# Moving early work between engines in a fused conditioning, mixture-of-experts and low-rank kernel

## What was changed

The bias one-hot row is computed between the first selection's product and its sum; the one-hot rows of groups 1 to 7 come after that. Its small input table is loaded by ScalarE's queue instead of GpSimd's. The remainders of experts 0 and 1 are made by VectorE instead of GpSimd. GpSimd casts group 1's activations instead of ScalarE. The Silu table is loaded by a small dummy activation earlier, the casts of experts 0 and 1 and the split of group 1 stand earlier in their engines' orders, Exp stands one place earlier, and one sum is written in another element order.

```diff
 # GpSimd
-            pool.dma_start(pick[:, :], pick_in).then_inc(s("pick_in"), 16)
...
+            shared_x_hi(0)
             pool.tensor_copy(sw2h[:, :, :].rearrange("p a b -> p (a b)"), sw2st[0:SC, :]).then_inc(s("sw_hi"), 1)
-            for e in range(POOL_WEIGHTS):
-                pool.wait_ge(s("rw_hi"), e + 1)
-                for raw, hi, lo in ((w13raw, w13h, w13l), (w2raw, w2h, w2l)):
-                    ins = pool.tensor_tensor(lo[:, e, :], raw[:, e, :], hi[:, e, :].bitcast(F32), ALU.subtract)
-                ins.then_inc(s("rw_split_pool"), 1)
+            shared_x_hi(1)
 # ScalarE
             act.dma_start(front[:, :], front_in).then_inc(s("front_in"), 16)
+            act.dma_start(pick[:, :], pick_in).then_inc(s("pick_in"), 16)
...
+            act.wait_ge(s("bias_ready"), 1)
+            act.activation(spare[:, :], bias[:, 0:1], ACT.Silu).then_inc(s("bias_ready"), 1)
             keep_xT(GROUPS - 1)
...
+            act.wait_ge(s("sw_split"), KC)
+            act.wait_ge(s("xt_ready"), TILES)
+            act.wait_ge(s("bias_ready"), 2)
+            routed_weight_hi(0)
             act.wait_ge(kept_early, 16 * (GROUPS - 2))
             shared_silu(0, 0)
             keep_raw(1)
-            shared_x_hi(1)
+            routed_weight_hi(1)
             shared_h_hi(0, 0, first=True)
             shared_silu(0, 1)
             act.wait_ge(s("sw_split"), KC + 1)
-            act.wait_ge(s("xt_ready"), TILES)
-            routed_weight_hi(0)
             shared_h_hi(0, 1)
             shared_silu(0, 2)
-            routed_weight_hi(1)
-            shared_h_hi(0, 2)
             act.wait_ge(s("m_sub"), 1)
             act.activation(r2[:, :, :], r1[:, :, :], ACT.Exp).then_inc(s("m_exp"), 1)
+            shared_h_hi(0, 2)
 # VectorE
+            one_hot_rows(0, GT)
...
+            weigh_rows(0, GT)
+            dve.wait_ge(s("pick_in"), 16)
+            dve.tensor_scalar(hot_out[:, :], pick[:, 0:BATCH], pick[:, BATCH + CH:BATCH + CH + 1].bitcast(F32),
+                              pick[:, BATCH + CH + 1:].bitcast(F32), ALU.is_equal, ALU.mult).then_inc(s("out_ready"), 1)
+            add_rows(0, GT)
+            one_hot_rows(GT, TILES)
...
             shifted(0)
+            shared_x_lo(1)
+            routed_weight_lo(0)
             hidden_mul(0, 0)
...
             hidden_lo(0, 1)
-            shared_x_lo(1)
+            routed_weight_lo(1)
             nearest(r3[:, :, :])
...
-            link(dve.tensor_tensor(ohb[:, :, :].rearrange("p e t -> p t e"), oh1[:, :, :], oh2[:, :, :], ALU.add))
+            link(dve.tensor_tensor(ohb[:, :, :], oh1[:, :, :].rearrange("p t e -> p e t"), oh2[:, :, :].rearrange("p t e -> p e t"),
+                                   ALU.add))
 # TensorE (WARM is 22)
-            ones(WARM)
+            ones(WARM + WARM // 2)
             pe.wait_ge(s("out_ready"), 1)
...
-            ones(WARM)
+            ones(4)
             condition(0)
...
-            pe.wait_ge(s("rw_split"), E - POOL_WEIGHTS)
-            pe.wait_ge(s("rw_split_pool"), POOL_WEIGHTS)
+            pe.wait_ge(s("rw_split"), E)
```

More of the change, by code:

```diff
@@ L49 @@
 FIRST_LANES = 36
-POOL_WEIGHTS = 2
 POOL_PLACES = 28
@@ L115, in adaln_ffn @@
         scl = at("scl", [P, 1], F32, early)
+        spare = at("spare", [P, 1], F32, early)
         idi = at("idi", [P, BATCH], I32, early)
@@ L267, in adaln_ffn @@
                      "r_equal r_scaled xs_hi xs_split g_done u_done sil_ready h_ready hh_ready hs_split z_done z_added "
-                     "rw_hi rw_split rw_split_pool "
+                     "rw_hi rw_split "
                      "xr_T xr_hi xr_split up_done silr_ready hr_ready hr_T hr_hi hr_split y_done y_kept "
@@ L376, in _, with shared_x_hi @@
                 pool.tensor_copy(sw13h[:, k, :], swst[:, k * 2 * SHARED:(k + 1) * 2 * SHARED]).then_inc(s("sw_hi"), 1)
-            pool.wait_ge(s("xtT_ready"), 2)
-            pool.tensor_copy(x_hi_of(0).rearrange("p a b -> p (a b)"), xT_of(0)[:, :, :].rearrange("p a b -> p (a b)")
-                             ).then_inc(s("xs_hi"), 1)
-            pool.tensor_copy(sw2h[:, :, :].rearrange("p a b -> p (a b)"), sw2st[0:SC, :]).then_inc(s("sw_hi"), 1)
-            for e in range(POOL_WEIGHTS):
-                pool.wait_ge(s("rw_hi"), e + 1)
-                for raw, hi, lo in ((w13raw, w13h, w13l), (w2raw, w2h, w2l)):
-                    ins = pool.tensor_tensor(lo[:, e, :], raw[:, e, :], hi[:, e, :].bitcast(F32), ALU.subtract)
-                ins.then_inc(s("rw_split_pool"), 1)
+            def shared_x_hi(i):
+                pool.wait_ge(s("xtT_ready"), i * 2 + 2)
+                pool.tensor_copy(x_hi_of(i).rearrange("p a b -> p (a b)"), xT_of(i)[:, :, :].rearrange("p a b -> p (a b)")
+                                 ).then_inc(s("xs_hi"), 1)
+            shared_x_hi(0)
+            pool.tensor_copy(sw2h[:, :, :].rearrange("p a b -> p (a b)"), sw2st[0:SC, :]).then_inc(s("sw_hi"), 1)
+            shared_x_hi(1)
             pool.wait_ge(s("r_digits"), 1)
@@ L692, in _, with one_hot_rows, weigh_rows, add_rows @@
             dve.wait_ge(s("front_in"), 16)
[L693 to L698, removed]
+            def one_hot_rows(t0, t1):
+                shape = [P, t1 - t0, E]
+                dve.tensor_tensor(hot[:, t0:t1, :], front[:, t0:t1].unsqueeze(2).broadcast_to(shape),
+                                  front[:, TILES:].bitcast(F32).unsqueeze(1).broadcast_to(shape), ALU.is_equal
+                                  ).then_inc(s("hot_ready"), 1)
+            one_hot_rows(0, GT)
             selected = [0]
-            def select_rows(t0, t1):
+            def weigh_rows(t0, t1):
                 link(dve.tensor_tensor(prod[:, 0:t1 - t0], *picks(t0, t1), ALU.mult))
+            def add_rows(t0, t1):
                 dve.tensor_reduce(wrow[:, t0:t1, :].rearrange("p t j -> p (t j)"),
@@ L721, in _ @@
             dve.wait_ge(s("hot_ready"), 1)
-            select_rows(0, GT)
+            weigh_rows(0, GT)
[4 more added lines that the diff above has]
+            one_hot_rows(GT, TILES)
+            dve.wait_ge(s("hot_ready"), 2)
             def shared_weight_lo(k):
@@ L733, in _ @@
             for i in range(1, GROUPS):
-                select_rows(i * GT, (i + 1) * GT)
+                weigh_rows(i * GT, (i + 1) * GT)
+                add_rows(i * GT, (i + 1) * GT)
             shared_weight_lo(0)
```

## The program it belongs to

```python
# block 0
w = weights[subjects]; b = bias[subjects]                  # per batch row
xt = einsum('bct,bcd->bdt', x, w) + b[:, :, None]          # conditioning
scores = softmax(xt @ gate_w.T); top_w, top_idx = top_k(scores, 2)
for e in range(8):
    h = silu(xt @ w1[e].T) * (xt @ w3[e].T)
    y = y + dense_w[:, e:e + 1] * (h @ w2[e].T)
z = silu(xt @ sw1.T) * (xt @ sw3.T) @ sw2.T                # shared expert
x = x + y + z
# block 1
H = x @ W.T + adapters(x)                                  # by adapter_idx
x = x + ((gelu(q(H) @ w_gating[0]) * (q(H) @ w_gating[1])) @ w_linear)   # q: 8-bit
```

## The kernel as it stood

| what | value |
|---|---|
| time before, median of 3 | 429.93 us (429.85 to 430.27) |
| the profiled execution's own time | 429.1 us |
| its span | 427.3 us |
| TensorE busy | 412.4 us (97%) |
| VectorE, ScalarE, GpSimd busy | 309.2, 249.0, 193.2 us |
| TensorE busy in 0 to 30.9 us (selection, with warm-up products) | 26.20 us |
| TensorE busy in 30.9 to 60 us (shared expert begins) | 25.03 of 29.10 us |
| TensorE busy in 60 to 115 us | 54.23 of 55.00 us |
| TensorE busy in 115 to 427 us | 306.90 of 312.00 us |
| DMA engines' mean share in 0 to 30.9 us | 0.99, 338 GB/s |

### Profiler output for the unedited kernel

One profiled execution on the slowest core, in us unless ns is written; L12 is line 12 of the kernel. 1 busy time (PEld: TensorE's weight loads), 2 busy tenths in 40 slices (PEclk: granted clock), 3 DMA queues, 4 the chain that ended last, 5 costly groups with the idle time before them and its releaser, 6 DMA issues.

```text
span 427.3 us, 8683 instructions
## 1 busy us (share of the span) xinstructions
PE 412.4 (97%) x2954; PEld 331.7 (78%) x2954; DVE 309.2 (72%) x728; ACT 249.0 (58%) x552; POOL 193.2 (45%) x198
## 2 busy tenths in 40 slices
PE   7999789999999999999999999999999999999996
PEld 5567578887889999999999998885665756657553
DVE  5987898997987666666666663759587786777845
ACT  2987544667335665556655654438475494664854
POOL 2404229900544544455445403646575575754020
PEclk9999999999999999999999999999999999999999
DMA  8998300000145554655555622321143232322111
GB/s 250 381 388 297 99 0 2 1 2 0 54 128 179 167 161 144 181 160 158 165 159 176 152 87 74 88 74 51 52 134 95 66 111 74 113 87 61 49 51 50
DMA packets 37290, 50.44 MB, mean 118 GB/s; under 512 B 4504, under 2 KB 30496, under 8 KB 37248
## 3 DMA queue, kind: packets, MB, share of 16 engines
q1 hardware_dynamic: 29600, 31.53, 21.8%
q0 software_dynamic: 6512, 17.71, 15.7%
q10 hardware_dynamic: 1136, 0.65, 0.6%
HBM read 32.18 MB, written 17.69 MB: 117 GB/s over the span
## 4 chain that ended last, share of the span: by engine, by line
PE 81%; ACT 8%; DVE 7%; issue 2%; DMA 2%; POOL 0%; DVEq 0%; ACTq 0%; POOLq 0%
PE bank L1132 16%; PE bank L1134 16%; PE bank L1133 15%; PE bank L1408 13%; PE bank L1423 6%; PE bank L1294 4%; ACT xtr L468 2%; PE bank L1333 2%; PE bank L1332 2%; PE bank L1314 2%; PE bank L1374 2%; ACT xtT L482 2%; PE bank L1222 1%; DVE hsf L761 1%; DMA pick<-in_pick 1%
## 5 line engine op out<-in xcount | busy, mean ns | idle before, releaser
L403 POOL DMA_INDIRECT xg<-kept,perm x71 | 68.1, 959 | 91.2 <-PE bank L1294 54.9
L1408 PE MATMUL bank<-h,wg 128*128 128x512 fp8e4 x256 | 61.6, 380 | 0.2 <-ACT ff L642 0.2
L1132 PE MATMUL bank<-w13h,xgl 128*128 x142 | 48.9, 344 | 0.4 <-issue 0.4
L1408 PEld LDWEIGHTS bank<-h,wg 128*128 128x128 fp8e4 x256 | 22.2, 98 | 33.9 <-ACT ff L642 13.3
L410 POOL DMA_INDIRECT ga<-slots_out,slot x32 | 32.8, 1026 | 33.3 <-SPq L349 17.3
L963 DVE TENSOR_TENSOR hrl<-bank,hrh 128x256 fp32r<-128x256 f32 (+1 forms) x36 | 15.1, 421 | 44.2 <-issue 36.5
L1134 PE MATMUL bank<-w13h,xgh 128*128 x142 | 45.5, 320 | 0.0
L1133 PE MATMUL bank<-w13l,xgh 128*128 x142 | 45.5, 320 | 0.0
L640 ACT ACTIVATE gel<-bank 128x512 bf16<-128x512 f32 x64 | 40.2, 627 | 6.4 <-PE bank L1408 3.2
L410 POOL DMA_INDIRECT gb<-slots_out,slot x32 | 37.7, 1178 | 9.8 <-issue 9.8
L642 ACT ACTIVATE ff<-bank 128x512 bf16<-128x512 f32 x64 | 40.6, 635 | 0.0
(11 more groups left out here) (199 smaller groups left out, 1167.8 us busy)
## 6 DMA issues: line engine op xcount, KB each, us to landing
slots_out<-yr SPq DMA_DIRECT2D x35, 256.0 KB
xres<-in_x SPq DMA_DIRECT2D x7, 512.0 KB, 10.3
kept<-xtr SPq DMA_DIRECT2D x7, 512.0 KB, 7.4
out_x<-fin SPq DMA_DIRECT2D x7, 512.0 KB
w13raw<-in_rw SPq DMA_DIRECT2D x8, 352.0 KB, 4.3
w2raw<-in_rw SPq DMA_DIRECT2D x8, 256.0 KB, 5.6
wgst<-in_wgate SPq DMA_DIRECT2D x16, 128.0 KB
xg<-kept,perm POOLq DMA_INDIRECT x71
```

The source lines that it names most:

```text
L403: pool.indirect_dma_start(out=xg[:, i % 2, j, :], out_offset=None, in_=kept, in_offset=bass.IndirectOffsetOnAxis(perm[:, 2 * i + j:2 * i + ...
L1132: pe.matmul(dst, al, bh, start=first, stop=False, skip_group_check=True)
L1408: ins = pe.matmul(bank[bk][:, :], wg8[:, kk, half, c * P:(c + 1) * P], h8[:, k, kk, :], start=(kk == 0), stop=(kk == KC - 1))
```

## Timing with the edit

Faster: a run takes 1.1% less time than it did.

The changed kernel takes 424.73 us (median of 5 runs, 423.97 to 425.70) against 429.85 us (429.12 to 430.27): ratio 0.9885, with a 95% interval of 0.9863 to 0.9906. The profiled execution took 424.73 us, with a span of 422.9 us (before 429.1 and 427.3).

A forecast was written before the change was run, and what follows sets the result against it. TensorE, busy 412.4 of 427.3 us, was taken to bound the kernel, gaining only from its waits before 60 us. 1.3 + 3.6 = 4.9 us, less perhaps 0.1 for GpSimd's casts: 429.9 - 4.8 = 425.1 us, range 423.6 to 427.4.

The forecast's parts named there:

- the head: Kernel's beginning, up to VectorE's first selected rows: ready about 1.7 us earlier, of which about 1.3 us survive.
- the start of the shared expert: Where TensorE waits for VectorE's halves, 1.4, 1.2 and 1.0 us: nearly all of the 3.6 us goes.
- The second term: Shared expert's start: GpSimd's subtractions move into VectorE's idle time, so nearly all 3.6 us of TensorE's waits go.
- The first term: Kernel's beginning: first product needs only its own one-hot row; selection and ScalarE's copies pace the next groups; 1.3 us gained.
- The way to slower: ScalarE waits for two experts' loads before the first hidden products, GpSimd's second cast slows selection: about 431 us, chance 0.07.

## Looking back

### Why the prediction was right, and where its terms were not

The main cause: GpSimd's subtractions of two experts' weights had been holding up VectorE, and TensorE had been waiting for VectorE. With only these subtractions moved to VectorE, and every other order as before, the kernel took 426.37 us beside 429.18 us, and TensorE's waiting between 30.5 and 52 us fell from 2.83 to 0.05 us. With four such subtractions added on GpSimd to the changed kernel, their results unused, the time rose from 424.73 to 427.59 us. The order of work can't explain either run.

**The total.** Predicted were 425.1 us, in a range of 423.6 to 427.4, and faster at 0.88; measured were 424.73 us. That the total came so close is partly luck. The prediction added 1.3 us for the head and 3.6 us for the start of the shared expert. In the profiled executions the head brought 0.3 us, the start of the shared expert 5.3 us (4.13 us up to the ranks, the products that follow VectorE's rank scan, and 1.17 us after them), and 1.2 us were lost again later.

**The second term, TensorE's waits at the start of the shared expert (predicted 3.6 us).** The mechanism was right. The prediction read it from one split that took 2.72 us beside GpSimd and 1.20 us without it. From the first shared product to the ranks TensorE took 20.36 us before and 16.23 us after, a gain of 4.13 us. With the move of the subtractions alone it took 16.49 us, a gain of 3.87 us; there VectorE made the remainders after the rank scan and not ahead of it. In the changed kernel VectorE made them ahead of it (0.89 and 0.69 us for an expert) and still finished earlier, since its other operations with two inputs in SBUF took their usual time: 0.42 us instead of 1.61 us for one of 128 x 256, and 0.69 us instead of 1.67 us for a hidden remainder. This agrees with the Trainium skill, "SBUF — State Buffer", section "Who interferes with whom": a VectorE instruction with two SBUF inputs contends with a GpSimd instruction that reads SBUF, and one of the two is blocked. With the GpSimd work added, a remainder of two SBUF inputs took 1.59 instead of 0.69 us and ended 0.54 us after GpSimd's subtraction did, while a product with one input in PSUM kept its length (0.67 us).

The term was too small because a sum of listed waits leaves time out: of the 4.13 us only 2.82 us are waits in the profile, and 1.31 us had been counted as busy. (A product of 128 x 512 is recorded with 0.39 us, though the next begins 0.23 us after it, so a short stop between them doesn't show as a wait.) One part of the change has no price in the prediction and was not run alone: the sum in another element order shortened VectorE's way to the rank scan by 0.63 us. As the scan ended only 0.15 us ahead of the ranks, TensorE would have waited about 0.5 us there without it (an estimate from these two numbers).

**A part of that term had another cause.** The prediction took the wait of 1.4 us for hidden remainders as GpSimd's work. 1.24 us of it lay at 60 us, long after GpSimd's subtractions had ended (45.8 us). It stayed at 1.22 us when only the subtractions were moved, and it returned at 1.22 us when only Exp was put back in the changed kernel, which then took 426.51 us. So it was the place of Exp, which the prediction did not price: Exp with its table load (0.42 and 1.28 us) used to stand between ScalarE's last cast of group 0 and the first Silu of group 1, and now falls into a wait of ScalarE. A total of waits over 130 us doesn't tell where they lie; their times in the timeline do.

**The first term, the head (predicted 1.3 us).** This step failed: the prediction let the selected rows, and ScalarE's copies of them, pace TensorE up to the shared expert. VectorE did what was foretold: the first rows were ready at 6.08 instead of 7.94 us and the last at 24.34 instead of 25.77 us. But the shared expert began only 0.3 us earlier, at 30.57 instead of 30.87 us. With the whole head put back the kernel took 424.98 us (ratio 0.9898, interval 0.9876 to 0.9919, against 0.9885, 0.9863 to 0.9906), which can't be told from 424.73 us. In all eight traces the shared expert began at 30.57 to 31.47 us with the new head (five, two of them with one more edit to it) and at 30.79 to 30.87 us with the old one (three).

TensorE waited 0.9 us for the second half of x's first group, whose load now stood behind the bias table's in ScalarE's queue (landing at 6.4 instead of 4.9 us), and 1.0 us for the identity table. At the first conditioning it was still 1.84 us ahead. Then the granted clock fell to 0.50 (1.2 GHz) from 8 to 14 us, the first group's eight transposes took 1.97 us instead of 1.09 us, and at the first router products the lead was 0.65 us. Some 0.3 us more went between 22 and 25 us, 0.24 us of them as issue, time in which TensorE waited for nothing that the profile shows. With the bias table's load alone back on GpSimd's queue, x and the identity table came in time and their waits vanished, but the eight transposes again took 1.97 us, 1.7 us went to issue, and the time was 423.96 us, no different beyond its interval.

The change also moved warm-up products, which the prediction left out: TensorE now does 33 ahead of the bias product and 4 behind it, instead of 22 and 22. In the three traces with 22 and 22 the first eight transposes took 1.09 us; in four of the five with 33 and 4 they took 1.97 us. No run moves the warm-up products alone, so it is not shown that they cost the head its gain. What else sets the head's end (DMA engines that are full from 5 to 30 us, issue) was not settled either.

**Given back.** From 54 to 274 us the lead fell from 5.60 to 4.34 us. About 0.5 us went before the routed experts' first product, where TensorE waited 0.94 us for the first gathered rows instead of 0.15 us, GpSimd's second gather having taken 1.48 us instead of 0.96 us. The rest lies in the routed pairs, 3.886 us each after and 3.860 us before. The prediction had let the later stages simply shift.

**The way to slower.** The prediction feared that ScalarE, casting two experts' weights before the first hidden products, would wait for their loads. That wait was 0.71 us for the second expert, and did not reach TensorE. Little was left, though: the scan ended at 46.65 us, 0.15 us ahead of the ranks.

### What to carry to other kernels

That GpSimd stands idle doesn't make its elementwise work free: look at the length of VectorE's two-input operations in the stretch where GpSimd runs, and compare it with the same operation elsewhere. Here VectorE took over four subtractions (3.2 us in sum) and still reached the rank scan 4.5 us earlier (45.96 instead of 50.49 us). Before a sum is made of waits, look each one up in the timeline; and when an engine's first result comes earlier, check that everything else its consumer needs, loads above all, comes earlier too.

### What the runs showed of the hardware beyond the expected

- The slowing goes both ways. In the kernel with GpSimd work added, a subtraction of 128 x 704 took 1.36 us, and 2.06 us where a VectorE remainder had begun 0.04 us ahead of it. A cast of 128 x 1024 took 2.10 us where it began 0.03 us behind a selection product (19.11 us in the changed kernel; the product took its usual 1.22 us), and 1.04 us where it began during a sum with one input (in the kernel with GpSimd work added; there the product after it took 1.41 us). In these rows whichever began first kept its length, and the other was longer.
- The granted clock averaged 0.56 from 10 to 15 us in the changed kernel's profile, mostly the lower level (1.2 GHz), after TensorE had waited 0.50, 0.88 and 1.03 us in turn; in the kernel with the head put back it was 1.00 (2.4 GHz) in that stretch, and the two spans differ by 0.1 us (422.9 and 422.8). A printed 1.00 this early is not proof of the higher level: in the kernel with the bias table back on GpSimd's queue it is 1.00 from 10 to 15 us, and yet the eight transposes at 10.56 us took 1.97 us, as they did in the changed kernel where it was 0.50.
- A routed pair takes TensorE 3.86 us in some executions (the kernel before, the one with GpSimd work added, the one with the bias table on GpSimd's queue) and 3.89 us in the others, with no wait of TensorE in the profile. Over 35 pairs that is 0.9 us. Its cause is open.
